# Token scatters paced by the shared blocks, softmax sums by a column of ones, and first routed rows turned between the projections, in a one-core mixture-of-experts and latent-attention kernel

**Trace summary.** How to read it: one execution, slowest core, us unless ns; L and a number is a source line. 1 busy time by engine, 2 the same in 40 slices (tenths; PEclk the granted TensorE clock), 3 DMA queues, 4 the chain that set the end, 5 groups by cost and what they waited for, 6 DMA issues and landing times.

```text
span 1396.6 us, 20699 instructions
## 1 busy us (share of the span) xinstructions
PE 1299.5 (93%) x6233; PEld 1053.9 (75%) x6233; DVE 776.3 (56%) x1365; ACT 686.6 (49%) x1243; POOL 695.6 (50%) x600
## 2 busy tenths in 40 slices
PE   5993399799999999999999799999999999999997
PEld 4782288788888888888887577777778777777776
DVE  6450013522222222222222599989989899999986
ACT  6420013322222222222222587777777777878775
POOL 5137730399406000510000467878877778888663
PEclk9996699999999999999999899999999999999999
DMA  8136520156424211321111423332333332323012
GB/s 275 43 112 239 205 83 31 40 186 191 125 59 139 67 61 61 114 87 56 61 61 47 142 59 62 74 61 55 62 73 59 77 75 46 77 36 75 16 46 92
DMA packets 82169, 123.35 MB, mean 88 GB/s; under 512 B 20177, under 2 KB 28497, under 8 KB 82065
## 3 DMA queue, kind: packets, MB, share of 16 engines
q1 hardware_dynamic: 51216, 60.62, 15.0%
q0 software_dynamic: 11312, 27.23, 8.8%
q10 hardware_dynamic: 19536, 34.17, 7.5%
HBM read 74.41 MB, written 39.05 MB: 81 GB/s over the span
## 4 chain that ended last, share of the span: by engine, by line
PE 72%; POOL 13%; issue 5%; DMA 3%; SPq 2%; DVE 2%; ACT 2%; POOLq 0%; ACTq 0%; DVEq 0%
PE bank L48 66%; DMA rot_sin<-sum_b 3%; POOL sum_b L594 2%; PE bank L1462 2%; POOL rot_sin L557 2%; POOL sum_b L597 2%; POOL rot L562 2%; PE bank L1402 2%; POOL store_b L606 2%; SPq L416 1%; POOL sum_b L599 1%; POOL sum_a_split L604 1%; PE bank L1576 1%; ACT sum_b L799 1%; SPq L417 1%
## 5 line engine op out<-in xcount | busy, mean ns | idle before, releaser
L48 PE MATMUL bank<-store_b,store_a 128*128 128x512 f32 (+1 forms) x1536 | 321.0, 361 | 6.0 <-DVE store_b L1292 3.1
L48 PE MATMUL bank<-slots,x_turned 128*128 x1296 | 321.1, 397 | 5.0 <-POOL slots L527 4.9
L48 PEld LDWEIGHTS bank<-store_b,store_a 128*128 128x128 f32 x1536 | 259.9, 191 | 62.9 <-issue 10.7
L48 PEld LDWEIGHTS bank<-slots,x_turned 128*128 128x128 f32 x1296 | 241.3, 190 | 55.1 <-issue 6.7
L957 DVE TENSOR_TENSOR hid_t<-bank,hid_t 128x512 fp32r<-128x512 f32 x70 | 48.4, 691 | 366.0 <-ACT hid_t L664 338.0
L48 PE MATMUL bank<-slots,hid_t 128*128 (+1 forms) x840 | 211.1, 400 | 24.8 <-issue 23.0
L48 PEld LDWEIGHTS bank<-slots,hid_t 128*128 128x128 f32 x840 | 155.2, 190 | 56.7 <-issue 25.4
L48 PE MATMUL bank<-store_b 128*128 128x512 f32 x768 | 190.4, 396 | 5.8 <-ACT bank L847 4.6
L48 PEld LDWEIGHTS bank<-store_b 128*128 128x128 f32 x768 | 139.7, 188 | 51.2 <-issue 24.2
L525 POOL CAST slots<-staging 128x512 f32 (+1 forms) x84 | 51.3, 611 | 187.7 <-PE bank L48 184.7
L1292 DVE TENSOR_TENSOR store_b<-p_store,store_b 128x512 fp32r<-128x512 f32 x128 | 136.3, 1066 | 4.7 <-ACT store_b L834 1.3
(11 more groups left out here) (209 smaller groups left out, 1928.0 us busy)
## 6 DMA issues: line engine op xcount, KB each, us to landing
staging<-in_w SPq DMA_DIRECT2D x56, 256.0 KB
sorted_y<-y_store ACTq DMA_DIRECT2D x54, 256.0 KB
rows<-sorted_x ACTq DMA_DIRECT2D x51, 260.0 KB
rot_sin<-sum_b SPq DMA_DIRECT2D x128, 64.0 KB, 2.1
staging<-in_wg SPq DMA_DIRECT2D x28, 256.0 KB
shared_y<-y_store ACTq DMA_DIRECT2D x16, 256.0 KB
raw<-in_wot SPq DMA_DIRECT2D x16, 256.0 KB, 2.9
acc<-in_x SPq DMA_DIRECT2D x16, 256.0 KB, 5.4
```

The costliest lines, as they stand in the source:

```text
L48: made = pe.matmul(out, a, b, start=first and n == 0, stop=last and n == len(pairs) - 1, skip_group_check=onto)
```

**Timings so far.**

| | before |
|---|---|
| time, median of 3 runs | 1399.07 us (1398.16 to 1403.07) |
| profiled execution, its own time | 1398.43 us |
| its span in the trace | 1396.6 us |
| TensorE (PE) busy | 1299.5 us, 93% |
| VectorE (DVE) busy | 776.3 us, 56% |
| GpSimd (POOL) busy | 695.6 us, 50% |
| ScalarE (ACT) busy | 686.6 us, 49% |

**Reference program.**

```python
def attn(x):                                  # 16 heads, 128 + 64 rotary dims, latent width 128
    c_Q, c_KV = x @ W_DQ.T, x @ W_DKV.T
    q = concat(heads(c_Q @ W_UQ.T), rope(heads(c_Q @ W_QR.T)))
    k = concat(heads(c_KV @ W_UK.T), rope(x @ W_KR.T))        # the rotary part is shared by the heads
    v = heads(c_KV @ W_UV.T)
    s = where(causal, clip(q @ k.T, -80, 80), -inf)
    return merge(softmax(s / sqrt(192)) @ v) @ W_O.T

def ffn(x):                                   # 7 routed experts, 3 per token, hidden width 512
    out = (silu(x @ Ws1) * (x @ Wsg)) @ Ws2   # the shared expert
    p = softmax(x @ gate_w + gate_b)
    idx = top_k(p + biases, 3)
    w = p[idx] / sum(p[idx])
    for e in range(7):
        out += expert_e(x) * sum(w * (idx == e))
    return out

xn = layernorm(x)
out = x + attn(xn) + ffn(xn)
```

**Patch.** It has three parts. First, the scatters are no longer issued in one run: `in_block` makes GpSimd wait for an event of a shared block before a scatter, six scatters to a block from block 5 on, and the seven padding scatters move behind the others; the gate arithmetic on VectorE is dealt out so that it is all done by the end of block 5. Second, the sums of the softmax are made by eight float32 matmuls a unit, with the probabilities or partial sums as the stationary operand and a column of ones as the moving one, so that they land with tokens on partitions; the high and low parts of the sums, their way through one row and through a DMA are left out, and `invert` reads PSUM and comes at the start of the next unit. Third, the rows of routed blocks 0 and 1 are turned in other banks (0 and 3), the first between the last two projections and the second after `up` of block 16, and the last latent tile is turned after that `up`. Two register loads are also written in another form.

The core of the diff (semaphore names, tiles, and lines that only rename a bank are left out):

```diff
@@ -266,7 +258,8 @@
         def turn_bank(n):
-            return banks[4 + n % 2]
+            return banks[{NT: 0, NT + 1: 3}.get(n, 4 + n % 2)]
...
@@ -329,7 +322,7 @@
             elif kind == "sums":
-                pe.wait_ge(on["rows_made"], n[0] + 1)
+                pe.wait_ge(on["ratio_made"], n[0] + 1)
...
@@ -448,13 +441,6 @@
                     head_weights(p + 1, 1)
-                sp.wait_ge(on["rows_made"], u + 1)
-                if u >= 2:
-                    sp.wait_ge(on["ratio_made"], u - 1)
-                for s in range(2):
-                    sp.dma_start(sum_store[:, u % 2, s].rearrange("p h t -> p (h t)"),
-                                 divisor_rows[s:s + 1, :].rearrange("o (p c) -> o p c", p=P)).then_inc(
-                        on[f"divisor_sent{s}{u % 2}"], 16)
             for tt in range(TB):
...
@@ -498,11 +484,19 @@
+            def in_block(n):
+                b, m = 5 + n // 6, n % 6
+                if m == 0:
+                    pool.wait_ge(on["mult_done"], b + 1)
+                elif m == 2:
+                    pool.wait_ge(on["y_evicted"], b)
+                elif m == 4:
+                    pool.wait_ge(on["silu_done"], b + 2)
+                elif m == 5:
+                    pool.wait_ge(on["hid_low"], b + 1)
             pool.wait_ge(on["zeros_in"], 16 * NE)
-            pool.wait_ge(on["padding_made"], 1)
-            for e in range(NE):
-                pool.indirect_dma_start(sorted_x, bass.IndirectOffsetOnAxis(ap=padding[:, e:e + 1], axis=0),
-                                        rows_a[:, NA, :], None).then_inc(on["padded"], 16)
             pool.wait_ge(on["share_made"], 1)
...
@@ -511,8 +505,14 @@
                 for j in range(TOP_K):
+                    in_block(TOP_K * t + j)
                     pool.indirect_dma_start(sorted_x, bass.IndirectOffsetOnAxis(ap=place[:, t, j:j + 1], axis=0),
                                             row_of(t), None).then_inc(on["scattered"], 16)
+            pool.wait_ge(on["padding_made"], 1)
+            for e in range(NE):
+                in_block(TOP_K * NT + e)
+                pool.indirect_dma_start(sorted_x, bass.IndirectOffsetOnAxis(ap=padding[:, e:e + 1], axis=0),
+                                        rows_a[:, NA, :], None).then_inc(on["padded"], 16)
...
@@ -533,8 +533,7 @@
             for o in range(1, NE):
-                need = nc.values_load(job_tab[0:1, 1, o:o + 1], engines=POOL_ONLY, min_val=NT, max_val=NBK,
-                                      skip_runtime_bounds_check_because="sums of counts of blocks made on the chip")
+                need = pool.value_load(job_tab[0:1, 1, o:o + 1], min_val=NT, max_val=NBK)
                 slot = nc.values_load(job_tab[0:1, 2, o:o + 1], engines=POOL_ONLY, min_val=0, max_val=SLOT,
...
@@ -600,11 +596,6 @@
                     rotate(u + 1)
-                pool.wait_ge(on["sums_high"], 2 * u + 1)
-                pool.tensor_tensor(sum_a_lo, sum_a[:], sum_a_hi.bitcast(F32), ALU.subtract)
-                pool.wait_ge(on["sums_high"], 2 * u + 2)
-                pool.tensor_tensor(sum_b_lo, sum_b[:], sum_b_hi.bitcast(F32), ALU.subtract).then_inc(
-                    on["sums_low"], 1)
                 n, j = divmod(u - 2, TOP_K)
...
@@ -715,7 +706,9 @@
                     turn(t - 1)
-                turn(NT - 1)
+                    if t == NT - 2:
+                        row_high(0)
+                        load_rows(3)
...
@@ -746,12 +739,12 @@
                     projections()
-                    row_high(0)
-                    load_rows(3)
                 if b >= 2 and b not in (NT, NT + 1):
                     evict(b - 2)
                 silu(b)
-                if b and b != NT:
+                if b == NT:
+                    turn(NT - 1)
+                elif b:
                     hid_high(b - 1)
...
@@ -795,7 +788,7 @@
                 if u >= 2:
-                    act.wait_ge(on["sums_low"], u - 1)
+                    act.wait_ge(on["dens_done"], u - 1)
                 act.activation(rot_raw, ring.bank("rotate", u), ACT.Copy).then_inc(on["rot_copied"], 1)
...
@@ -875,13 +865,6 @@
                 round_high(u, 4)
-                act.wait_ge(on["sum_step"], 4 * u + 1)
-                if u:
-                    for s in range(2):
-                        act.wait_ge(on[f"divisor_sent{s}{(u - 1) % 2}"], 16 * ((u - 1) // 2 + 1))
-                act.activation(sum_a_hi, sum_a[:], ACT.Copy).then_inc(on["sums_high"], 1)
-                act.wait_ge(on["sum_step"], 4 * u + 4)
-                act.activation(sum_b_hi, sum_b[:], ACT.Copy).then_inc(on["sums_high"], 1)
                 if u + 1 < NU:
...
@@ -897,10 +880,6 @@
                                    ACT.Copy).then_inc(on["o_high"], 1)
-                act.wait_ge(on["dens_done"], u + 1)
-                act.activation(divisor_rows[:].rearrange("s (p c) -> s c p", p=P),
-                               ring.bank("sums", u)[0:2, :].rearrange("s (c p) -> s c p", p=P), ACT.Copy).then_inc(
-                    on["rows_made"], 1)
             for tt in range(TB):
...
@@ -990,7 +969,9 @@
                     turn(t - 1)
-                turn(NT - 1)
+                    if t == NT - 2:
+                        scale(0)
+                        row_low(0)
...
@@ -1214,9 +1195,10 @@
                     projections()
-                    scale(0)
-                    row_low(0)
-                if b and b != NT:
+                    turn(NT - 1)
+                    scale(1)
+                    row_low(1)
+                elif b:
                     hid_low(b - 1)
...
@@ -1226,8 +1208,8 @@
                     shift_of(7)
-                if b in (4, 6):
-                    for _ in range(10 if b == 4 else 6):
+                if b in (4, 5):
+                    for _ in range(3 if b == 4 else 10):
                         next(gate, None)
...
@@ -1236,18 +1218,15 @@
                 if b == 3:
-                    for _ in range(10):
+                    for _ in range(11):
                         next(gate, None)
                 if b == 4:
-                    for _ in range(8):
+                    for _ in range(12):
                         next(gate, None)
                 if b == 5:
-                    for _ in range(12):
-                        next(gate, None)
-                if b == 6:
                     for _ in gate:
                         pass
-                if NT < b + 1 < NBK:
+                if NT + 1 < b + 1 < NBK:
                     scale(b + 1 - NT)
...
@@ -1322,12 +1301,12 @@
-                for s in range(2):
-                    dve.wait_ge(on[f"divisor_sent{s}{u % 2}"], 16 * (u // 2 + 1))
-                dve.reciprocal(inv_store[:, u % 2], sum_store[:, u % 2]).then_inc(on["inverted"], 1)
+                sums = ring.bank("sums", u)[:, 0:8].rearrange("p (n h t) -> p n h t", n=2, h=2)
+                dve.wait_ge(on["dens_done"], u + 1)
+                dve.reciprocal(inv_store[:, u % 2], sums).then_inc(on["inverted"], 1)
                 dve.wait_ge(on["inverted"], u + 1)
-                dve.tensor_tensor(ratio[:, u % 2], inv_store[:, u % 2, :, 0], sum_store[:, u % 2, :, 1],
-                                  ALU.mult).then_inc(on["ratio_made"], 1)
+                dve.tensor_tensor(ratio[:, u % 2], inv_store[:, u % 2, :, 0], sums[:, :, 1], ALU.mult).then_inc(
+                    on["ratio_made"], 1)
...
@@ -1336,6 +1315,8 @@
             for u, (p, b) in enumerate(units):
+                if u:
+                    invert(u - 1)
                 clip(u, 0)
...
@@ -1344,8 +1325,6 @@
                 clip(u, 4)
-                if u:
-                    invert(u - 1)
                 take_low(u, 2)
...
@@ -1396,7 +1375,11 @@
                 pe.wait_ge(on["turn_low"], NT + r - 1)
-                if r < 2:
+                if r == 0:
+                    pe.wait_ge(on["silu_done"], NT)
+                elif r == 1:
+                    pe.wait_ge(on["y_evicted"], NT)
+                elif r < 4:
                     pe.wait_ge(on["lat_low"], NT)
...
@@ -1536,7 +1518,8 @@
                     turn(t - 1)
-                turn(NT - 1)
+                    if t == NT - 2:
+                        turn_block(0)
...
@@ -1544,8 +1527,10 @@
                     projections()
-                    turn_block(0)
                 up(b)
+                if b == NT:
+                    turn(NT - 1)
+                    turn_block(1)
                 if b and b != NT:
...
@@ -1655,16 +1640,17 @@
                     made.then_inc(on["o_done"], 1)
-                pe.wait_ge(on["sums_low"], u + 1)
-                pe.wait_ge(on["unit_rounded"], 1)
                 ring_bank_free(pe, "sums", u)
-                row = ring.bank("sums", u)[0:2, :].rearrange("p (h t) -> p h t", h=2)
-                first = [s[0].rearrange("p (h t) -> p h t", h=2)[:, :, 0:P] for s in (p_hi, p_lo)]
```

(45 more changed lines are left out.)

**Effect.** New time over old: 0.9698, so faster.

The changed kernel takes 1357.77 us (median of 4 runs, 1356.18 to 1358.26), against 1398.78 us for the kernel before in the same comparison. The ratio is 0.9698, with a 95% interval of 0.9678 to 0.9719: 3.0% faster. The prediction said 1334 us, with a range of 1318 to 1354, so the direction was right and the time lies above the range.

What follows compares the result with a forecast made beforehand. The prediction took TensorE, busy 93% of the span, to bound the kernel. Its terms, summed as 50 + 15 + 3 - 3 = 65 us, took 1399 to 1334 us, with a range of 1318 to 1354.

Steps and rivals of the forecast that it cites:

- The stops, 50 us: In the shared blocks, TensorE's two idle stretches (23.05 and 21.36 us) give back 44 us, slow matmuls around them 6 more.
- 6 us for the clock: Around TensorE's idle stretches in the shared blocks, matmuls run slow at half the granted clock; by estimate 6 us come back.
- waits for something remote, which can only be the earlier store: In the shared blocks, ScalarE's eviction waits 43.1 us for the output buffer's earlier store, starved by the scatters' traffic.
- The turns and the gate, 0 us together: Gate arithmetic in block 5 may hold up one hidden-low subtraction, plus 3; turns amid the projections fill small gaps, minus 3.
- Attention, 15 us: Softmax sums: GpSimd's low-part wait (8.7 us), the divisors' DMA (3.4) and its copy and low part (about 3) go.
- the matmuls of the sums: In an attention unit, eight float32 matmuls take about as long as the six before (0.93 us): about 0.
- a cost of over 1.5 us a unit: Attention's eight float32 matmuls cost this; with starved store and late expert weights, about 1410 us; slower by over 0.5%: 0.02.

**Why the prediction was right in direction and too low in time.**

**The main cause.** The kernel got faster because GpSimd no longer issues its 55 indirect DMAs in one unbroken run. With the pacing taken out of the changed kernel and nothing else, it took 1409.56 us in place of 1357.77; a pause after every sixth scatter in its place gave 1355.42. Before, TensorE stood still twice in the shared blocks, for 23.05 and 21.36 us, and the granted clock was 0.50 of full speed, 1.2 GHz, from 120 to 140 us. The time still lies above the range because two other terms were wrong: the 15 us expected of attention did not come, and the routed blocks lost 13.2 us to which the prediction gave no term.

**The stops, 50 us: right in size, wrong in mechanism.** The prediction took the 44 us of the two stops and 6 us for the clock; measured, the first routed eviction comes 55.2 us sooner, and pacing alone is 52.1 us of it. But it said that ScalarE's store of the shared output was starved by the scatters' traffic. The trace of before contradicts that. The output buffer has two halves, so the eviction that waited 34.54 us until 168.32 us needed the store of the one two before it (start, length, engine, line):

```profile
97.61 0.33 ACTq L680 DMA_DIRECT2D shared_y<-y_store  x1
```

The DMA queues (packets, MB, share of the 16 engines) show that the 144 packets of that store, on ScalarE's queue q10, all moved between 97 and 101 us:

```profile
q10 hardware_dynamic: 144, 0.26, 17.4%
```

Then, from 112 to 165 us, q10 had next to none, with the scatters (q0) taking half of the DMA engines' time:

```profile
q0 software_dynamic: 3229, 10.71, 52.2%
...
q10 hardware_dynamic: 3, 0.00, 0.0%
```

Whether the count of that store's completion reached ScalarE late the trace does not show, but another ScalarE instruction, which in the program waits for matmuls alone and for no DMA, has the same "remote" in front of it:

```profile
133.18 0.60 ACT L664 ACTIVATE hid_t<-bank 128x512 fp32r<-128x512 f32 x1 [9.20 <-remote]
```

And with rows cut from 520 numbers to 8, which lowered the traffic from 213 to 10 GB/s, the unpaced kernel was as slow as with whole rows (1409.93 against 1409.56 us). The step of the mechanism that failed is "waits for something remote, which can only be the earlier store": a releaser that the profile calls remote was taken for the last DMA that touched the buffer. That the size came out right all the same owes something to luck: the 44 us were read from TensorE's own stops, and the change ended them for another reason than the one given. The Trainium skill, page "SBUF — State Buffer", section "Who interferes with whom", says that a DMA never contends with a compute engine; as far as the bytes go the two unpaced runs agree. Beyond the bytes the measurement goes against it: issuing such DMAs without a pause stopped VectorE, ScalarE and TensorE alike. Why it does is open: no run here shows which resource the engines lack in that time. That TensorE stalls even inside a product, with single matmuls 2.1 to 2.8 us apart, speaks against any semaphore of the program. A lack of loaded code is one candidate. For the kernel before the trace speaks against it as far as TensorE goes: the queue that the profile calls instruction (q8) moved a packet of 16 KB at 107.4 us, ahead of both stops, and the next at 184.6 us, behind both, with 119 matmuls between them as between that one and the one after. In the kernel without pacing, though, such a packet came at 149.6 us, in the middle of the stop, 142 matmuls after the one at 81.7 us and so later than usual, so there the candidate stands.

**The turns and the gate, 0 us together: about right.** With the pacing taken out, the first routed eviction came at 287.9 us against 291.0 before, so the rest of the change is worth 3 us up to there. The two terms (+3 and -3) were not measured apart.

**Attention, 15 us: a step that missed.** The prediction took the matmuls of the sums for equally long, from sixteen small matmuls of the counting that took 1.73 us. Those had float32r operands and one row in the trace each. A float32 call stands in the trace twice, so the eight calls are sixteen rows and take 1.70 us a unit where the six took 0.93: 24.6 us over 32 units. The prediction had named a cost of over 1.5 us a unit as one way in which it could fail, and this one came true. The Trainium skill, page "FP8 and Floating Point Precision", section "TensorE Precision Notes", says that true float32 takes four passes through the array; this trace shows two rows a call and 0.21 us for it (1.70 / 8), twice the 0.11 us (1.73 / 16) of a float32r call and not four times as much. The savings were underestimated as well: beside the wait for GpSimd's low part (8.7 us) the output products got 11 us shorter (190.4 to 179.4 us), probably since the ratio came earlier (ScalarE had waited 33.9 us for it), and a wait of 4.6 us for ScalarE's rescaling went. Gain (24.3 us) and loss cancel: with the sums of before put back, the kernel took 1355.40 us, with the same ratio to before (0.9698) as the changed one, and from the last routed eviction to the end it is 625.4 us before and 625.2 after.

**The register loads: left out of the sum.** The prediction said nothing of them. In the changed kernel TensorE's load ahead of each of the 54 routed blocks checks its value. With the check replaced by one maximum the kernel took 1345.62 us, 12.2 less, and 9.9 of the 13.2 us that the routed blocks had lost came back. The steps from one eviction to the next show it: 9.1 us before; in the changed kernel about 10.1 us for the first seven, when GpSimd splits weights nearly all the time, and 9.25 later; without the check 9.1 to 9.2 for most of the early ones and 9.1 later. It does not matter whether the check stands between the two loads or behind them (1357.81 us). The 3.3 us that did not come back have no cause shown.

**The sum.** The prediction had -50 for the stops, -15 for attention, and +3 and -3 for the gate and the turns, -65 us in all. Measured in the trace it is -55.2, +13.2 and -0.2, which gives -42.2. In terms of the span the forecast was off by 22.8 us: 14.8 of attention and 13.2 of the routed blocks (9.9 of them the checked load), less 5.2 that the stretch up to the routed blocks gave beyond it. Without TensorE's check the time was in the range (1345.62 us).

**What to carry to other kernels.**

Break a long run of indirect DMAs on GpSimd with a short pause every few issues, such as a wait for those issued so far; here that was worth 54 us (1409.56 to 1355.42), the events of other work were not needed, and fewer bytes did not help. Price a float32 matmul by two rows a call when the rows at hand are of float32r; here that held with one moving column. Read the small hunks too: a register load with a bounds check, once per block on the engine that sets the end, cost 12 us, nearly as much as the whole rewrite of the sums was expected to bring (15).

**What was unexpected of the hardware.**

- GpSimd's indirect DMAs, issued 1.26 us apart without a pause, nearly stopped the other engines: 12 matmuls and no VectorE instruction in 40 us, and 7 matmuls with rows of 8 numbers. The cause is open. With a pause of 2.0 to 3.5 us after six issues there were 186 matmuls in the same 40 us.
- The check of one register load on TensorE's queue cost about 0.1 us a block while GpSimd had little to do (5.0 us over the last 46 steps, against the kernel without it) and about 0.7 us while GpSimd split weights nearly all the time (4.9 us over the first seven).
- A float32 matmul of one moving column took 0.21 us, and the trace has it as two rows of 0.11 us.
